# Slot placing in two attention bodies: three lumps on VectorE cut into six pieces and moved to earlier units

## What was changed

In bodies 4 and 6, place_a, place_b and place_c no longer run behind the maxima of units 11, 13 and 15. Each is cut in two, and the six pieces run at units 3, 4, 5, 7, 8 and 9. The operations, their operands and their order are the same; the steps that semaphores count are renumbered, since the slots now come before the statistics of the sequence. The third group, in the last body, is as it was.

```diff
         DVE_STEPS = ("st1 st2 st3 st4 st5 st6 st7 st0 pk0 sl0 pk1 sl1 pk2 pkd sl2 tables onehot".split(),
-                     "st0 st1 st2 pk0 st3 sl0 st4 pk1 st5 sl1 st6 pk2 sl2 st7 pk3 pkd sl3 tables onehot".split())
+                     "st0 st1 st2 pk0 sl0 st3 st4 pk1 sl1 st5 st6 pk2 sl2 st7 pk3 pkd sl3 tables onehot".split())
...
-        def place_a(v, occ, G):
+        def place_a(v, occ, G, half=None):
...
-            v.wait_ge(rs_["act_step"], act_at(occ, f"p{G}"))
+            if half != 1:
+                v.wait_ge(rs_["act_step"], act_at(occ, f"p{G}"))
...
-            if G == 0:
+            if G == 0 and half != 1:
...
-            chain(nc.vector.tensor_tensor(rest_e[:], counts, room_e[:], ALU.subtract))
-            chain(nc.vector.tensor_tensor(over_e[:], rest_e[:].unsqueeze(2).to_broadcast([P, NE0, 4]),
-                                          block_at[:, 0:4].unsqueeze(1).to_broadcast([P, NE0, 4]), ALU.is_gt))
-            chain(nc.vector.tensor_reduce(blocks_e[:], over_e[:], AX_X, ALU.add))
+            if half != 1:
+                chain(nc.vector.tensor_tensor(rest_e[:], counts, room_e[:], ALU.subtract))
+                chain(nc.vector.tensor_tensor(over_e[:], rest_e[:].unsqueeze(2).to_broadcast([P, NE0, 4]),
+                                              block_at[:, 0:4].unsqueeze(1).to_broadcast([P, NE0, 4]), ALU.is_gt))
+                chain(nc.vector.tensor_reduce(blocks_e[:], over_e[:], AX_X, ALU.add))
+            if half == 0:
+                return
...
-        def place_b(v, occ, G):
+        def place_b(v, occ, G, half=None):
...
+            if half == 0:
+                return
             chain(nc.vector.tensor_tensor(q, r, s1, ALU.mult))
...
-        def place_c(v, occ, G):
+        def place_c(v, occ, G, half=None):
...
+            if half == 0:
+                return
             chain(nc.vector.tensor_tensor(past_e[:], upto_e[G % 2][:].unsqueeze(1).to_broadcast([P, NBLK, NE0]),
...
-            late = {"pick_a": (0, 13), "pick_b": (0, 14), "pos": (1, 0), "place_a": (1, 5), "place_b": (1, 6), "place_c": (1, 7)}
+            late = {"pick_a": (0, 13), "pick_b": (0, 14), "pos": (1, 0)}
+            PLACE_EARLY = {3: (place_a, 0), 4: (place_a, 1), 5: (place_b, 0), 7: (place_b, 1), 8: (place_c, 0), 9: (place_c, 1)}
+            PLACED_IN = {4: (0, PLACE_EARLY), 6: (1, PLACE_EARLY)}
...
+                if routed and b in PLACED_IN and at in PLACED_IN[b][1]:
+                    G, pieces = PLACED_IN[b]
+                    place, half = pieces[at]
+                    place(v, routes, G, half)
```

More of the change, by code:

```diff
@@ L597, in place_b @@
             q, r, s1, s2 = q_g[:, 0:nt, :], r_g[:, 0:nt, :], s1_g[:, 0:nt, :], sel2_all[:, ts, :]
[L598 to L601, removed]
+            if half != 1:
+                chain(nc.vector.tensor_tensor(q, pos, wide(room_e), ALU.is_ge))
+                chain(nc.vector.tensor_tensor(q, q, wide(jump_e), ALU.mult))
+                chain(nc.vector.tensor_tensor(r, pos, wide(next_e), ALU.add))
+                chain(nc.vector.tensor_tensor(r, r, q, ALU.add))
+            if half == 0:
+                return
             chain(nc.vector.tensor_tensor(q, r, s1, ALU.mult))
@@ L613, in place_c @@
             counts = pos_g[:, NE0 * nt:NE0 * (nt + 1)]
[L614 to L617, removed]
+            if half != 1:
+                chain(nc.vector.scalar_tensor_tensor(out=moved_e[:], in0=rest_e[:], scalar=0.0, in1=jump_e[:], op0=ALU.is_gt, op1=ALU.mult))
+                chain(nc.vector.tensor_tensor(next_e[:], next_e[:], counts, ALU.add))
+                chain(nc.vector.tensor_tensor(next_e[:], next_e[:], moved_e[:], ALU.add))
+                chain(nc.vector.scalar_tensor_tensor(out=room_e[:], in0=blocks_e[:], scalar=float(T), in1=rest_e[:], op0=ALU.mult, op1=ALU.subtract))
+            if half == 0:
+                return
             chain(nc.vector.tensor_tensor(past_e[:], upto_e[G % 2][:].unsqueeze(1).to_broadcast([P, NBLK, NE0]),
```

## The computation

```python
x = L0_attn_x                                     # 8 sequences x 512 tokens x 128, fp32
x = x + 0.5 * _L0_ffn_ref(_layernorm(x), ...)     # "moe0": 8 experts, top 2
x = x + _L0_attn_ref(_layernorm(x), ...)          # "attn": 16 heads of 8
x = x + 0.5 * _L0_ffn_ref(_layernorm(x), ...)     # "moe0" again: the change prepares its routing
x = x + 0.5 * _L1_ffn_ref(_layernorm(x), ...)     # "moe1": 16 experts, top 2, and a shared one
x = x + _L1_attn_ref(_layernorm(x), ...)          # "ssm": a scan over the tokens
x = x + 0.5 * _L1_ffn_ref(_layernorm(x), ...)     # "moe1" again
# routing of _L0_ffn_ref
logits = xf @ w_router
probs = softmax(logits)
topk_w, topk_idx = top_k(probs, 2)
```

## The kernel as it stood

| | us |
|---|---|
| median of 3 runs | 1469.15 |
| the runs | 1468.4 to 1480.79 |
| the profiled execution, its own time | 1480.3 |
| its span | 1478.6 |
| VectorE busy in the span | 1152.3 (78%) |
| TensorE busy in the span | 1279.2 (87%) |
| ScalarE busy, GpSimd busy | 886.1 (60%), 517.3 (35%) |

### Profiler output for the unedited kernel

The page is one execution under the profiler, slowest core; times in us unless marked ns, Lnnn a source line. Parts: engine busy times, 40 slices in busy tenths (PEclk is TensorE's granted clock), DMA queues, the critical chain, the costliest instruction groups (busy, mean ns, idle before and its releaser), DMA issues.

```text
span 1478.6 us, 20417 instructions
## 1 busy us (share of the span) xinstructions
PE 1279.2 (87%) x6496; PEld 771.1 (52%) x6496; DVE 1152.3 (78%) x2430; ACT 886.1 (60%) x1402; POOL 517.3 (35%) x757
## 2 busy tenths in 40 slices
PE   5579989778999869979778999989999889899998
PEld 5357768512222322322266777766666345666665
DVE  6377879789999989898456989878786664787875
ACT  5467667437888858868666676733433467434432
POOL 6653326454534524522243334533530110200100
PEclk9779999969999999999989999999999999999999
DMA  8432264342222212210061122263644011055344
GB/s 286 111 96 67 82 214 144 108 123 85 65 67 85 82 46 71 86 36 23 16 257 51 50 72 79 71 151 83 135 90 99 8 32 27 0 117 116 87 88 115
DMA packets 88679, 133.94 MB, mean 91 GB/s; under 512 B 16756, under 2 KB 42836, under 8 KB 87548
## 3 DMA queue, kind: packets, MB, share of 16 engines
q1 hardware_dynamic: 81404, 117.93, 28.3%
q0 software_dynamic: 7168, 14.69, 3.4%
HBM read 82.23 MB, written 47.45 MB: 88 GB/s over the span
## 4 chain that ended last, share of the span: by engine, by line
PE 53%; DVE 24%; issue 9%; ACT 6%; DMA 3%; another core or an unknown queue 1%; POOL 1%; SPq 1%; DVEq 0%; ACTq 0%; POOLq 0%
PE bank L1545 6%; DVE shared L2155 5%; PE pair L894 5%; PE pair L896 5%; PE pair L895 5%; PE bank L2233 4%; PE pair L1457 3%; PE pair L1459 3%; PE pair L1458 3%; DVE shared L950 3%; PE pair L2215 3%; PE pair L2147 3%; ACT shared L2223 2%; DMA shared<-p_coef_rows 1%; PE bank L964 1%
## 5 line engine op out<-in xcount | busy, mean ns | idle before, releaser
L2155 DVE TENSOR_REDUCE shared<-pair 128x2 f32<-128x1024 f32 x256 | 309.7, 1218 | 35.9 <-PE pair L2147 32.7
L2223 ACT ACTIVATE shared<-pair 128x1024 f32<-128x1024 f32 x256 | 260.5, 1021 | 56.8 <-PE pair L2215 54.5
L950 DVE TENSOR_TENSOR shared<-shared 128x512 fp32r<-128x512 f32 x232 | 194.3, 846 | 99.6 <-ACT shared L940 63.2
L894 PE MATMUL pair<-shared 128*128 128x512 f32 x464 | 202.6, 437 | 21.6 <-issue 11.4
L1512 ACT ACTIVATE shared<-pair 128x512 f32<-128x512 f32 x144 | 85.6, 595 | 179.0 <-PE pair L1459 170.1
L896 PE MATMUL pair<-shared 128*128 128x512 f32 x464 | 190.8, 411 | 0.0
L895 PE MATMUL pair<-shared 128*128 128x512 f32 x464 | 190.8, 411 | 0.0
L935 ACT ACTIVATE shared<-pair,shared 128x512 f32<-128x512 f32 x168 | 115.8, 689 | 73.3 <-PE pair L896 67.9
L1457 PE MATMUL pair<-shared 128*128 128x512 f32 x288 | 154.0, 535 | 5.1 <-DVE shared L1467 5.1
L635 POOL DMA_INDIRECT xs_rows<-shared,slots x112 | 114.1, 1019 | 83.6 <-issue 26.9
L2233 PE MATMUL bank<-shared 128*9 128x512 f32 x1024 | 135.9, 603 | 4.5 <-ACT shared L2223 3.7
(11 more groups left out here) (380 smaller groups left out, 2262.2 us busy)
## 6 DMA issues: line engine op xcount, KB each, us to landing
shared<-p_coef_rows SPq DMA_DIRECT2D x64, 512.0 KB
shared<-xs_rows SPq DMA_DIRECT2D x42, 256.0 KB
ys_rows<-shared SPq DMA_DIRECT2D x42, 256.0 KB
w_keep<-shared SPq DMA_DIRECT2D x8, 1024.0 KB
shared<-w_keep SPq DMA_DIRECT2D x16, 512.0 KB
shared<-p_q_parts SPq DMA_DIRECT2D x64, 96.0 KB
shared<-p_k_parts SPq DMA_DIRECT2D x64, 96.0 KB
xs_rows<-shared SPq DMA_DIRECT2D x1, 5376.0 KB, 18.1
```

The costliest lines, as they stand in the source:

```text
L894: nc.tensor.matmul(out_bank, w_hi, x_hi, start=start, stop=False)
L950: nc.vector.tensor_tensor(hl[u % RING][:], hid[u % RING][:], hh[u % RING][:], ALU.subtract).then_inc(s["dve_done"], 1)
L2155: nc.vector.tensor_reduce(mneg[:, i, 2 * c:2 * c + 2], pair_of("max", b, m)[:], AX_X, ALU.max, negate=True).then_inc(s["mx_read"], 1)
L2223: nc.scalar.activation(probs[st % 2][:, 2 * p:2 * p + 2, :], pair_of("exp", b, 2 * st + p)[:], ACT.Exp, scale=scale).then_inc(s["exp_done" ...
```

## Timing with the edit

About level: a run takes 0.45% less time than it did.

| | before | changed |
|---|---|---|
| median of 20 runs, us | 1476.29 | 1468.62 |
| range of the runs, us | 1468.4 to 1483.87 | 1461.43 to 1479.43 |
| span of the profiled execution, us | 1478.6 | 1466.2 |

The ratio is 0.9955 with a 95% interval of 0.9935 to 0.9976: of 1476.29 us that is 6.6 us less, somewhere between 3.5 and 9.6 (the two medians lie 7.7 apart). Twenty runs put the kernel before 7 us above the median of three runs that stood in its table.

A forecast was written before the change was run, and what follows sets the result against it. VectorE and TensorE together were taken to bound the loop. Body 4's net saving of about 3 us (7.6 back, 4.6 added) plus body 6's 0.3 gave 1469.15 less 3.3, or 1465.8 us, range 1460 to 1473.

The forecast's parts named there:

- What body 4 gets back: Stretch out of body 4, the old place: moving the placing away returns about 7.6 of its 7.96 us excess.
- What makes the old place dear: Old place in body 4: mostly GpSimd, busy 5.82 of the lumps' 8.79 us; product L602 takes 1.20 instead of 0.22.
- What the new place costs: Stretch into body 4: pieces cost 5.80 us less some 1.2 of filled VectorE gaps, so 4.6 us added.
- The prediction's way to end slower: New place: pieces delay exponentials by 5.80 us, old place returns only 4 a body; 1473 us. Over 1% slower: chance 0.03.
- Body 6: Both stretches of body 6, without row additions or a split: finer pieces save 0.3 us.
- The sum: Attention stage: about 3 us from body 4 and 0.3 from body 6, 3.3 us in all, reaching the kernel's end.

## Review

### Why the prediction was right

The prediction was right in direction and mechanism for body 4, the larger part of its sum; the saving that it gave was small, and its nearness to the measured time is partly luck.

Some words first. The attention stage runs one body for each sequence, and a stretch is the time from one residual update of VectorE to the next: one leads into body 4 and holds the new place of its slot placing, one leads out of it and holds the old place; the same goes for body 6. Lumps are the three parts of the placing as they ran before, pieces the six of the change. The split is GpSimd's work that cuts q into bf16 parts.

**What body 4 gets back.** This is the main cause of the gain. The prediction let the old place return 7.6 us. It returned 7.99 and 7.86: the stretch out of body 4 went from 57.63 and 57.49 us to 49.64 and 49.63, the length of a body without any placing (49.67).

**What makes the old place dear.** The prediction named GpSimd's split of q beside the middle lump. Shown: with nothing changed but the split held back, that lump took 2.34 us instead of 4.59 and the stretch 55.26 instead of 57.63. That is 2.37 of the 7.96 us by which the stretch exceeded an ordinary one; the other 5.6 stayed. The middle and the last lump in the kernel before (length, busy time by engine, clock):

```profile
547.28:551.87 4.59, 0.61 (x8) 0.15 (x4) 4.28 (x10) 1.03 (x2) 4.22 (x6) 0.92 0.01 4
554.89:557.24 2.35, 2.35 (x9) 0.26 (x12) 2.08 (x9) 1.29 (x2) 1.59 (x5) 0.50 0.07 22
```

In the kernel before the slowdown is picky. Beside the split, on VectorE's and GpSimd's timelines:

```profile
550.69 0.22 DVE L605 TENSOR_REDUCE slot_f<-q_g 128x8 f32<-128x64 f32 x1
550.94 0.89 DVE L606 CAST slots<-slot_f 128x16 uint32<-128x16 f32 x1
```

```profile
548.75 1.15 POOL L1891 TENSOR_TENSOR shared<-shared 128x512 f32<-128x512 f32 x1
...
550.66 1.15 POOL L1894 TENSOR_TENSOR shared<-shared 128x512 bf16<-128x512 f32 x1
```

A product (L602, from 548.78) took 1.20 us instead of the 0.22 it takes in body 6, and the cast 0.89 instead of 0.17. Each ended within 0.1 us of GpSimd's instruction beside it (549.98 and 549.90, 551.83 and 551.81), while the reduction ran beside the second of these and kept its 0.22. The Trainium skill, page "SBUF — State Buffer", section "Who interferes with whom", says that a VectorE instruction with two inputs in SBUF contends with a GpSimd instruction that reads SBUF, that casts can, and that a reduction does not; the trace agrees, with these three numbers. The split does not go away in the changed kernel: it now meets row additions of body 4 (L324, one takes 1.29 us instead of 0.34), and the stretch is still no longer than an ordinary one.

**What the wait does to TensorE.** The lump held back VectorE's normalizing of the attention output (L2257), which frees a PSUM bank for the projection of k. TensorE's wait for it in the stretch out of body 4, in the kernel before, in that kernel with the split held back, and in the changed one, where the lines are L1815 and L2269 (engine line, waited for: total, times, longest):

```profile
PE bank L1805 <- DVE shared L2257: 5.7, 1, 5.7
```

```profile
PE bank L1805 <- DVE shared L2257: 3.5, 1, 3.5
```

```profile
PE bank L1815 <- DVE shared L2269: 1.1, 1, 1.1
```

The wait shrinks by 2.2 us with a lump that is 2.25 shorter. After the 5.7 us of idle time the clock stood at 0.50 during the third lump (the second line of the lumps above); in the changed kernel the stretch runs at 1.00 throughout.

**What the new place costs.** Predicted 4.6 us, measured 4.68 (58.16 less 53.48), or 4.42 between the two profiles in which the clock drops ahead of the pieces. The prediction reckoned 5.8 us of pieces less 1.2 of filled gaps. The pieces last 6.23 us there, with VectorE busy 5.23. Over the stretch VectorE is idle 4.79 us (58.16 less 53.37), where it was idle 4.89 before (53.48 less 48.59); 1.00 of the 4.79 lies inside the pieces, so about 1.1 us of other gaps were filled (4.89 less 3.79). What the prediction left out is TensorE: at the new place too it waits for VectorE's normalizing (2.2 us instead of 0.4), and the clock stood at 0.50 and 0.57 during the fourth and fifth piece:

```profile
PE bank L2276 <- DVE shared L2269: 2.2, 1, 2.2
```

```profile
523.98:525.30 1.32, 1.32 (x8) 0.13 (x8) 1.15 (x6) 1.32 (x2) 0.83 (x4) 0.50 0.00 0
526.45:527.24 0.79, 0.79 (x6) 0.07 (x4) 0.65 (x5) 0.71 (x2) 0.00 (x0) 0.57 0.00 0
```

What that costs no run separates from the rest of the 4.68. The prediction's way to end slower let each piece delay the exponentials by its full length and the old place return only 4 us; neither happened.

**What the cut is worth.** It depends on the place. With the lumps moved whole, both stretches of body 4 took 110.07 us, 1.0 less than before; with the pieces 107.80, another 2.3 less. With the pieces at the old place it was 111.41, no gain at all. With whole lumps at the old place and the split held back it was 108.74, though the stretch after these two, with a drop of the clock, was 1.4 to 1.9 us longer than before. With the pieces there and the split held back it was 111.19 (3.66 us of a clock drop ahead of it taken off), but the last piece met the split again. So in body 4 move and cut pay together, and neither alone makes the 3.3 to 3.4 us (predicted 3) of the change; each of these variants was profiled once.

**Body 6: a term that may have been too small.** The prediction gave it 0.3 us, for finer pieces. Its two stretches took 103.06 and 101.48 us in the kernel before and 101.75 and 100.53 in the changed one, so the gain lies anywhere from nothing (101.48 against 101.75) to 2.5 us. In four profiles with pieces, early or late, they took 100.53 to 101.75 us, in four with whole lumps, early or late, 101.48 to 103.35. The two groups overlap, so that the cut gains something here is likely, not shown, and how much stays open.

**The sum.** Attention gained 4.62 us between two profiles without the drop ahead of body 4, and 4.39 between two with it, where 3.3 were predicted. Crossing the pairs, with 3.66 us taken off for the drop, gives 2.9 and 6.1, nearly all of that difference from body 6; body 4 alone gains 3.2 to 3.6 however they are paired. The whole kernel gained 6.6 us with an interval of 3.5 to 9.6: the predicted 3.3 is half of that and just below the interval, the 4.5 of attention lies inside it. Whether the other 2 us are more than scatter is not shown. The first mixture of experts, 13 us shorter in the first profile of the change than in that of before, is not their place: profiled again, the kernel before reached its first residual update at 374.2 us, the changed kernel at 374.0 and 373.4. That 1465.8 and 1468.62 us lie so near each other is partly luck: the prediction began from a median of three runs, 7 us under that of twenty. From 1476.29 the predicted saving would have ended at 1473.0 us, the upper end of its range.

### What to carry to other kernels

Price a small task by what runs beside it, not by its operations: in this kernel the same placing cost 8 us as three lumps beside GpSimd's split, 5.6 with the split held back, and 4.7 as six pieces in units without it. Find such places by comparing the same line at two times of one trace (1.20 against 0.22 us). Cutting a task to the size of the gaps paid here only after it had left the bad neighbour; beside it, the cut bought body 4 nothing.

### What was not expected of the hardware

The clock falls after the same wait in some executions and not in others. At the seam of bodies 3 and 4 TensorE idles 2.57 us for VectorE in both profiles of the kernel before, and 2.57 and 2.56 in both of the changed one. In one of each the clock then stays at 1.00; in the other it falls (0.55 and 0.56 over the next stretch of ten microseconds), and the stretch into body 4 is 3.4 to 3.7 us longer. In three of the eight profiles this happened, and in each of the three the stretch into body 2 was longer too (53.62 to 53.64 us instead of 49.66 to 49.70): some 7.5 us together, more than the change is worth. It does not decide the whole time: the changed kernel took 1467.96 us with the two drops and 1470.52 without them. The Trainium skill, page "TensorE: Matmul & The Clock Gate", section "What's actually happening", says that how many matmuls a kernel runs at the lower clock at its start varies from run to run; no run here looked at the start, but in mid-kernel the traces show a variation of this kind. The first pair of profiles alone would have put the gain of attention at 2.45 us, about half of what like pairs show.
